# New engine orders, warming transposes in five groups, latent values in pieces of 256 bytes, and ones stored early, in an attention and expert kernel

### Which function is being tuned?

```python
xn = layernorm(x)                                   # x: 8 x 512 x 256
# first branch: 16 heads of 16, keys and values from a latent of 64, rope on q and k
q = rope(xn @ Wq + bq); k, v = split((xn @ Wdown + bdown) @ Wup + bup); k = rope(k)
# softmax over the 16 heads g of the same token t, not over tokens:
att = softmax(einsum('bthd,btgd->bthg', q, k) / 4)
s = einsum('bthg,btgd->bthd', att, v) @ Wout + bout
# second branch: full attention over the 512 tokens, 16 heads of 16
q, k, v = split(xn @ W_qkv + b_qkv)
attn_out = softmax(q k^T / 4) v
gate = softmax(xn @ W_gate + b_gate)                # 8 experts, the top 2 kept
moe = sum over experts of (xn @ W_experts[e] + b[e]) * kept gate
out = x + s * silu(attn_out + moe)
```

### What was edited?

The single group of 30 warming transposes becomes five groups of 22, 6, 6, 6 and 6, put at different places in TensorE's order. Some GpSimd steps (building the strip, the halved bias, three weight splits) now wait for named VectorE steps (`BEHIND`). The latent values' DRAM buffer and `v_rel` have the tile number q innermost, so that a piece of the load is 16 x 4 numbers (256 bytes) where it was 16 (64 bytes). `onesf`, which stores the rows of ones for the later pairs into `fk`, moves from behind the third set's rows of maxima to behind the first `stA`. The orders of all five engines are new. The old orders are in the listing above; of the new ones the beginnings are shown.

```diff
-WARM = (30,)
+WARM = (22, 6, 6, 6, 6)
...
 PE_ORDER = """
-warm.0@0 tr.0@0 tr.1@1 tr.2@2 vg.1@3 vg.0@0 vg.3@2 vg.2@3 xs.1@45 qk.0@2 lat@3 xs.0@45 qk.1@0 sel.0.0@2 sel.0.1@1 qk.2@4 mk.1@5 mv.1@2 sel.1.0@3
-sel.1.1@0 mv.0@4 qk.3@1 S.0.2@67 S.0.0@45 S.1.1@23 mq.0@0 mk.0@6 mq.1@1 S.1.0@67 S.0.1@45 moe.3.0.0@23 gT@0 moe.3.0.1@23 S.0.3@01 moe.3.0.2@23 eb@4567
...
+warm.0@0 warm.1@0 tr.1@1 warm.2@0 tr.0@2 warm.3@0 tr.2@1 vg.1@0 vg.0@3 qk.0@2 vg.2@1 vg.3@4 qk.1@5 xs.1@01 qk.3@4 sel.1.0@5 sel.1.1@0 sel.0.0@1 lat@2
+S.0.2@01 S.0.1@45 S.0.3@67 mq.1@3 mq.0@0 sel.0.1@2 qk.2@3 S.0.0@45 mk.0@2 mk.1@1 xs.0@67 mxT.0@0 S.1.3@45 gT@3 mv.0@2 mv.1@1 eb@4567 moe.2.0.0@03
+S.1.1@67 moe.2.0.1@03 moe.3.0.0@12 S.1.0@45 S.1.2@67 moe.3.0.1@12 moe.2.0.2@03 S.2.2@45 moe.2.0.3@03 moe.3.0.2@12 moe.0.0.0@67 S.3.2@45 moe.3.0.3@12
+moe.0.0.1@67 mxT.1@0 moe.0.0.2@67 T.0.1@45 moe.0.0.3@67 moe.0.1.0@01 S.2.0@45 moe.0.1.1@01 S.2.3@23 moe.0.1.2@01 S.3.0@45 T.0.3@67 moe.0.1.3@01
+moe.3.1.0@23 S.3.1@67 moe.3.1.1@23 S.3.3@45 moe.3.1.2@23 T.1.1@67 T.0.0@01 moe.3.1.3@23 moe.1.0.0@45 T.1.0@01 moe.1.0.1@45 S.2.1@67 moe.1.0.2@45
...
 ACT_ORDER = """
-k_rq k_rk xn.0 xn.1 wh.2 xn.2 xn.3 xh.1 xh.0 wh.3 xh.2 wh.1 v.1 v.0 v.3 wh.6 v.2 xe.1 wh.5 qh.0 ge wh.4 lh xe.0 qh.1 se.0.1 se.0.0 qh.2 wh.9 mke.1
...
+k_rq xn.1 xn.0 xh.1 wh.2 xn.3 xn.2 xh.0 xh.2 v.1 wh.4 v.0 wh.3 wh.1 v.2 v.3 qh.0 wh.5 qh.1 xe.1 ge qh.3 se.1.0 se.0.0 se.1.1 lh k_rk wh.7 mqe.1 wh.6
+se.0.1 qh.2 mqe.0 mke.1 mke.0 xe.0 gc wh.9 ebc.1 ebc.0 wh.8 ex.0.1@0 sc.0.0 sc.0.1 ex.0.3@1 sc.0.2 sc.0.3 ex.0.0@2 ex.1.1@3 ex.1.0@4 ex.1.2@5 sc.1.0
...
 DVE_ORDER = """
-st.0 st.1 sh.0 st.2 sh.1 sh.2 wl.2 xl.1 xl.0 wh.0 xl.2 wl.0 lg.1 lg.3 lg.0 wl.3 wl.1 lg.2 ga ql.0 gc1 ll wl.5 ql.1 gc2 ql.2 gc3 wl.4 mve.0 mve.1
...
+st.0 st.1 sh.0 sh.1 st.2 sh.2 xl.1 wl.2 wh.0 wl.0 xl.0 xl.2 wl.1 wl.3 lg.0 lg.3 lg.2 lg.1 ga ql.0 ql.1 gc1 wl.4 gc2 ql.3 mx.0.2 ll gc3 wl.5 mx.0.1
+mx.0.3 mx.0.0 ql.2 mx.1.3 m1.0 m2.0 mve.0 mve.1 mx.1.1 mx.1.0 mx.1.2 mx.2.2 md.2.0 mx.3.2 md.3.0 m1.1 m2.1 md.3.1 md.2.1 mx.2.0 mx.2.3 mx.3.0 mx.3.1
...
 POOL_ORDER = """
-k_ident k_hot k_far k_vone k_half k_iota rs.0 k_ones k_swap rs.1 k_vones k_cone rs.2 k_strip k_onecol k_pick wl.6 k_bias wl.9 wl.7 wl.8 rwk ad.0.1
-stB.1.1 stB.0.1 ad.0.2 rwq stB.0.0 k_sums ad.0.3 ae.0 stB.1.0 ad.1.1 vrl ad.1.2 ad.1.3 ae.1 hb.0 hb.1 xa.0 hb.2 xa.1 xa.2 hb.3.0 xa.3.0 hb.3.1 xa.3.1
+k_vone k_iota k_ident k_onecol k_hot k_half rs.0 rs.1 k_vones k_ones k_cone rs.2 k_swap k_far k_strip k_bias wl.7 wl.6 wl.8 wl.9 rwq stB.1.1 stB.0.1
+ad.0.1 stB.0.0 rwk ad.0.2 stB.1.0 ad.0.3 ae.0 k_sums k_pick ad.1.1 vrl ad.1.2 ad.1.3 ae.1 hb.0 xa.0 hb.1 hb.2 xa.1 xa.2 hb.3.1 xa.3.1 hb.3.0 xa.3.0
 """
 SP_ORDER = """
-x.0 x.1 x.2 ld.2 ld.3 ld.0 ld.1 ld.6 ld.5 ld.4 ld.9 ld.8 rowb ld.7 stA.0.1 stA.1.1 stA.1.0 ebl vst stA.0.0 mkd row.0 mqd row.1 row.2 onesf xag wol
-lrow row.3 row.4 smv onv out.1 out.0 out.2 out.3
+x.0 x.1 x.2 ld.2 ld.0 ld.1 ebl ld.4 ld.3 ld.5 ld.8 rowb ld.6 ld.7 ld.9 stA.0.0 stA.0.1 onesf stA.1.1 stA.1.0 mqd row.0 mkd row.1 vst row.2 wol xag
+lrow row.3 row.4 smv onv out.3 out.2 out.0 out.1
...
+BEHIND = {('k_strip',): [('sh', 0), ('sh', 1), ('sh', 2)], ('k_bias',): [('gc3',)], ('wl', 7): [('gc3',)], ('wl', 8): [('gc3',)], ('wl', 9): [('gc3',)]}
 UNITS = {op[1:]: int(word.partition("@")[2]) for op, word in zip(ORDERS["act"], ACT_ORDER.split()) if op[0] == "ex"}
 
 
@@ -225,7 +227,7 @@
         def sem(name):
             return ctx.enter_context(nc.semaphore(name))
 
-        v_dram = nc.dram_tensor("v_dram", [T, D], F32, kind="Internal").ap()
+        v_dram = nc.dram_tensor("v_dram", [P, H, DH, TILES], F32, kind="Internal").ap()
 
 
         arena = ctx.enter_context(nc.sbuf_tensor("arena", [P, 52800], F32))
@@ -260,7 +262,7 @@
         gq = sb("gq", [P, GQ, P])
         gk = sb("gk", [P, GQ, P])
         v_one = sb("v_one", [P, TILES, H, DH + 1])
-        v_rel = sb("v_rel", [P, T // GT, DH + 1])
+        v_rel = sb("v_rel", [P, GQ, DH + 1, TILES])
         xT_hi = sb("xT_hi", [P, CH, T], F32R)
         xT_lo = sb("xT_lo", [P, CH, T], F32R)
         latent_at = free[0]
@@ -337,7 +339,8 @@
         ring_at = ([free[0] + 4096 * i for i in range(own)] + [w_at + 4096 * i for i in range(early)] + [experts_at + 4096 * i for i in range(late)])
         probs = [at(f"probs{i}", [P, 2, T], a) for i, a in enumerate(ring_at)]
 
-        v_sb = attn = x_in
+        attn = x_in
+        v_sb = x_in.rearrange("p t d -> p (t d)").rearrange("p (n d q) -> p n d q", n=H, q=TILES)
         psum = ctx.enter_context(nc.psum_tensor("psum", [P, 8, T], F32))
 
 
@@ -458,11 +461,11 @@
             if name == "vst":
                 on.wait_ge(*done("mve", 0))
                 on.wait_ge(*done("mve", 1))
-                queue.dma_start(v_dram.rearrange("(t p) d -> p t d", p=P), v_sb[:]).then_inc(D_["v_stored"], 16)
+                queue.dma_start(v_dram, v_sb[:]).then_inc(D_["v_stored"], 16)
             if name == "vrl":
                 on.wait_ge(D_["v_stored"], 16)
                 for k in range(GT):
-                    queue.dma_start(v_rel[k::GT, :, 0:DH], v_dram.rearrange("(g t) (n d) -> t n g d", t=GT, d=DH)[k]).then_inc(D_["v_loaded"], 16)
+                    queue.dma_start(v_rel[k::GT, :, 0:DH, :], v_dram.rearrange("(g t) n d q -> t n g d q", t=GT)[k]).then_inc(D_["v_loaded"], 16)
             if name == "row":
                 n = i[0]
                 on.wait_ge(*done("m2", n))
@@ -669,7 +672,7 @@
                     on.wait_ge(*done("mex", s, 1))
                     for n in range(4):
                         for q in range(4):
-                            last = pe.matmul(psum[32 * q:32 * q + DH + 1, BANKS[name, s][0], P * n:P * n + P], v_rel[:, GQ * q + 4 * s + n, :],
+                            last = pe.matmul(psum[32 * q:32 * q + DH + 1, BANKS[name, s][0], P * n:P * n + P], v_rel[:, 4 * s + n, :, q],
                                              mp[:, s % 2, q, P * n:P * n + P], start=True, stop=True)
                 if name == "on":
                     on.wait_ge(*done("rec"))
@@ -956,7 +959,7 @@
                     on.wait_ge(D_["rowb_in"], 16)
                     for n in range(len(X_SETS)):
                         on.wait_ge(*done("tr", n))
-                    last = dve.tensor_tensor(v_sb[:, 2 * k:2 * k + 2, :], by_tile(bank("mv", k)),
+                    last = dve.tensor_tensor(v_sb.rearrange("p n d q -> p q (n d)")[:, 2 * k:2 * k + 2], by_tile(bank("mv", k)),
                                              rowb[:, R_MV:R_MV + D].unsqueeze(1).broadcast_to([P, 2, D]), ALU.add)
                 if name == "mx":
                     j, q = i
@@ -1049,6 +1052,8 @@
                 on.wait_ge(semaphore, n)
 
             def step(name, *i):
+                for other in BEHIND.get((name, *i), ()):
+                    on.wait_ge(*done(*other))
                 if name == "k_ident":
                     after(pool.memset(ident[:], 0.0), inner["j_ident"], 1)
                     last = pool.affine_select(out=ident[:], in_=ident[:], compare_op=ALU.not_equal, fill=1.0, base=0, pattern=[[-1, P]], channel_multiplier=1)
@@ -1083,7 +1088,7 @@
                 if name == "k_vone":
                     last = pool.memset(v_one[:, :, :, DH:DH + 1], 1.0)
                 if name == "k_vones":
-                    last = pool.memset(v_rel[:, :, DH:DH + 1], 1.0)
+                    last = pool.memset(v_rel[:, :, DH, :], 1.0)
                 if name == "rs":
                     two = x_tiles(*i)
                     on.wait_ge(*done("k_half"))
```

More of the change, by code:

```diff
@@ L89 @@
 PE_ORDER = """
-warm.0@0 tr.0@0 tr.1@1 tr.2@2 vg.1@3 vg.0@0 vg.3@2 vg.2@3 xs.1@45 qk.0@2 lat@3 xs.0@45 qk.1@0 sel.0.0@2 sel.0.1@1 qk.2@4 mk.1@5 mv.1@2 sel.1.0@3
-sel.1.1@0 mv.0@4 qk.3@1 S.0.2@67 S.0.0@45 S.1.1@23 mq.0@0 mk.0@6 mq.1@1 S.1.0@67 S.0.1@45 moe.3.0.0@23 gT@0 moe.3.0.1@23 S.0.3@01 moe.3.0.2@23 eb@4567
-mxT.0@0 moe.3.0.3@23 S.2.2@01 moe.2.0.0@67 moe.0.0.0@45 moe.2.0.1@67 moe.0.0.1@45 S.1.2@01 moe.2.0.2@67 S.3.0@23 moe.2.0.3@67 moe.0.1.0@01
-moe.0.0.2@45 S.1.3@23 moe.0.0.3@45 moe.0.1.1@01 mxT.1@6 moe.0.1.2@01 S.2.1@23 S.2.0@45 moe.0.1.3@01 moe.3.1.0@67 S.3.1@23 moe.3.1.1@67 T.0.2@45
@@ L94 @@
[L94 to L97, removed]
@@ L98 @@
-at.0@5 S.6.1@23 T.4.0@01 T.5.2@67 T.5.1@23 S.6.0@01 pv.1.0@4 T.4.1@67 T.5.3@01 S.6.3@23 mpv.3@5 S.7.0@67 T.2.2@23 T.5.0@01 pv.1.1@4 mxT.4@5 mst.2@0167
-pv.1.2@4 pv.2.0@5 T.4.2@01 T.4.3@23 mpv.2@6 pv.2.1@5 T.6.2@23 T.7.0@01 T.6.0@67 pv.1.3@4 pv.2.2@5 T.6.1@01 T.7.1@67 at.1@4 pv.2.3@5 pv.3.0@23 T.7.3@01
-T.7.2@67 T.6.3@45 pv.3.1@23 at.2@6 pv.3.2@23 on@0145 pv.3.3@23 at.3.0@4 at.3.1@5 wo.0@0 wo.1@4 wo.2@5 wo.3@0
+warm.0@0 warm.1@0 tr.1@1 warm.2@0 tr.0@2 warm.3@0 tr.2@1 vg.1@0 vg.0@3 qk.0@2 vg.2@1 vg.3@4 qk.1@5 xs.1@01 qk.3@4 sel.1.0@5 sel.1.1@0 sel.0.0@1 lat@2
@@ new lines @@
+ms.0@0123 T.1.2@67 moe.1.0.3@45 ms.1@2367 pv.0.0@4 mxT.2@5 ms.2@0167 T.0.2@23 pv.0.1@4 ms.3@0123 pv.0.2@4 moe.1.1.0@56 T.1.3@01 moe.1.1.1@56 S.6.2@23
```

(28 more changed lines are left out.)

### What did one profiled run look like?

How to read it: one execution, slowest core, us unless ns; L and a number is a source line. 1 busy time by engine, 2 the same in 40 slices (tenths; PEclk the granted TensorE clock), 3 DMA queues, 4 the chain that set the end, 5 groups by cost and what they waited for, 6 DMA issues and landing times.

```text
span 131.2 us, 2700 instructions; the slowest of 8 cores (121.5 to 131.2 us)
## 1 busy us (share of the span) xinstructions
PE 114.3 (87%) x1062; PEld 75.5 (58%) x1062; DVE 87.9 (67%) x155; ACT 78.2 (60%) x112; POOL 57.9 (44%) x92
## 2 busy tenths in 40 slices
PE   5956999977999999997986299999989999999880
PEld 5935988854657877575642047667742544345560
DVE  0277358899887999968999218896386621054792
ACT  5959299890722044658205055856996889898210
POOL 5669688087242309999993000083000002004660
PEclk9995599999999999999999855999995999999999
DMA  2999941234591591763887981000000000047004
GB/s 60 196 292 317 275 188 31 53 83 136 178 116 17 90 72 42 123 127 67 135 24 83 155 140 28 0 0 6 9 0 0 0 6 4 10 58 107 3 0 160
DMA packets 8800, 11.12 MB, mean 85 GB/s; under 512 B 1316, under 2 KB 6228, under 8 KB 8788
## 3 DMA queue, kind: packets, MB, share of 16 engines
q1 hardware_dynamic: 7956, 8.86, 31.1%
q0 software_dynamic: 832, 2.10, 11.1%
HBM read 5.79 MB, written 1.05 MB: 52 GB/s over the span
## 4 chain that ended last, share of the span: by engine, by line
PE 56%; DMA 14%; DVE 12%; ACT 6%; SPq 4%; issue 4%; POOL 1%; DVEq 0%
PE psum L599 12%; PE psum L617 11%; PE psum L520 10%; PE psum L636 8%; DMA fk<-ones 7%; PE psum L657 4%; DMA x_in<-in_x 4%; DVE negmax L965 4%; DMA fq<-mparts 3%; SPq L476 3%; DVE z L1018 3%; PE psum L672 2%; PE psum L686 2%; PE psum L622 2%; ACT mp L847 2%
## 5 line engine op out<-in xcount | busy, mean ns | idle before, releaser
L965 DVE TENSOR_REDUCE negmax<-psum 128x2 f32<-128x1024 f32 x32 | 38.1, 1221 | 13.1 <-PE psum L599 13.1
L823 ACT ACTIVATE probs<-psum 128x1024 f32<-128x1024 f32 x32 | 31.7, 1029 | 18.5 <-PE psum L599 18.3
L599 PE MATMUL psum<-fq,fk 50*128 50x512 f32 x64 | 14.8, 497 | 5.1 <-DMA fk<-ones 3.4
L617 PE MATMUL psum<-probs,v_one 128*17 128x512 f32 (+1 forms) x160 | 17.9, 555 | 0.1
L755 POOL TENSOR_TENSOR s_half<-th,rowb 128x256 f32<-128x256 f32 (+1 forms) x5 | 3.1, 622 | 31.2 <-DVE th L1031 31.2
L599 PE MATMUL psum<-fk,fq 48*128 48x512 f32 x64 | 14.7, 461 | 1.6 <-DVE x_in L959 1.5
L599 PEld LDWEIGHTS psum<-fq,fk 50*128 50x128 f32 x64 | 6.3, 202 | 14.6 <-ACT probs L823 4.8
L1128 POOL TENSOR_TENSOR w_lo<-w_raw,w_hi 128x1024 fp32r<-128x1024 f32 x4 | 10.1, 2518 | 7.6 <-ACT w_hi L782 7.6
L1156 POOL TENSOR_TENSOR acc<-acc,su 128x512 f32<-128x512 f32 x4 | 5.2, 1288 | 15.5 <-ACT su L834 15.4
L834 ACT ACTIVATE su<-psum,combine 128x256 f32<-128x256 f32 x16 | 6.3, 475 | 9.5 <-PE psum L636 9.4
L599 PEld LDWEIGHTS psum<-fk,fq 48*128 48x128 f32 x64 | 6.6, 200 | 7.2 <-issue 2.4
(11 more groups left out here) (144 smaller groups left out, 240.0 us busy)
## 6 DMA issues: line engine op xcount, KB each, us to landing
w_raw<-in_w SPq DMA_DIRECT2D x4, 512.0 KB, 10.4
w_raw<-in_w SPq DMA_DIRECT2D x4, 256.0 KB, 7.4
fk<-parts POOLq DMA_DIRECT2D x6, 128.0 KB, 3.7
fq<-parts POOLq DMA_DIRECT2D x6, 128.0 KB, 4.2
v_dram<-x_in SPq DMA_DIRECT2D x1, 512.0 KB, 3.2
rk<-mraw SPq DMA_DIRECT2D x4, 128.0 KB, 4.9
rq<-mraw SPq DMA_DIRECT2D x4, 128.0 KB, 4.8
v_rel<-v_dram POOLq DMA_DIRECT2D x8, 64.0 KB, 9.0
```

The costliest lines, as they stand in the source:

```text
L599: last = pe.matmul(slot(name, *i)[:, y, :], a[64 * y:64 * y + rows, j, P * tile:P * tile + P], b[64 * y:64 * y + rows, j, :], start=True, ...
L617: last = pe.matmul(psum[32 * h:32 * h + DH + 1, b, n], v_one[:, kt, 4 * g + h, :], unit[:, h % 2, n], start=(kt == 0), stop=(kt == TILES - 1))
L823: last = act.activation(probs[n][:], slot("T", j, kt), ACT.Exp, scale=SCALE)
L965: last = dve.tensor_reduce(negmax[:, first + q:first + q + each + 1:each], slot("S", j, q), AX, ALU.max, negate=True)
```

### How fast was the old version?

| what | value |
|---|---|
| times of 3 runs, us | 132.6, 133.6, 143.97 |
| median, us | 133.6 |
| the profiled execution's own time, us | 133.34 |
| its span (slowest core, 5), us | 131.2 |
| spans of the 8 cores, us | 121.5 to 131.2 |
| TensorE busy | 114.3 us, 87% of the span |
| VectorE, ScalarE, GpSimd busy, us | 87.9, 78.2, 57.9 |
| packets by DMA, bytes | 8800, 11.12 MB |

### What happened to the run time?

New time over old: 0.905, so faster.

The changed kernel took 120.66 us (median of 4 runs, 120.38 to 120.8) against 133.66 us for the kernel before (132.6 to 143.97): a ratio of 0.905, 95% interval 0.899 to 0.911. The 128.9 us of the prediction and its range, 125.3 to 133.0 us, lie above it. The ratio leaves out the run of 143.97 us, one of the slow executions that lie well above the fastest of the same kernel.

The account below looks back on a forecast made before the run. The prediction took TensorE to bound the kernel, late where it runs dry or has the lower clock, both near 70 us. Its sum was 133.6 - 3.5 (transfers) - 1.0 (warming) - 0.5 (VectorE) + 0.3 (strided write) = 128.9 us, range 125.3 to 133.0.

Parts of the forecast that it names:

- TensorE bounds the kernel: Whole kernel: TensorE busy for 87% of the slowest core's span, late where it runs dry or at the lower clock.
- the transfers near 65 us: Rows of ones issued beside eight loads of latent values; early ones and larger loads were to gain 3.5 us.
- the ones' early place: Near 65 us: issuing the ones early, with larger loads, should remove TensorE's wait; no separate size given.
- 4 us at the lower clock: From 76 to 80 us the granted clock is 0.50, 1.2 GHz; about 2 us of it to be regained.
- the maxima's rows: Set 2's row, called minima, travels the same crowded queues and remains, so 3.5 us of 5.4 is counted.
- The 3.7 us of weight loads: Near 70 us: 3.7 us more of issue in TensorE's weight loads while it idles for the ones.
- the 3.4 us of wait: Near 70 us: TensorE idles 3.4 us for the ones; about all of it was to go.
- VectorE gains at most 0.5 us: VectorE's short steps: losing GpSimd's company there was to gain at most 0.5 us.
- the new orders nothing: The engines' new orders were counted as zero, with a wide error.
- warming gives 1.0 us: At the start, clock 0.50 from 11 to 14 us: warming saves some 2.5 us, most given back, 1 us counted.
- the strided write costs VectorE about 0.3 us: VectorE's strided write of latent values was to cost perhaps 0.3 us.
- The way to the other side: New order puts another late transfer ahead of TensorE: idle 3 us, 1.2 GHz again, 136.5 us; slower given 0.12.

### Why was the prediction wrong?

The kernel became faster, as forecast, but by 13.0 us and not by 4.7. The main cause of the outcome: TensorE no longer runs dry in two places, near 28 us and near 70 us, and so no longer drops to 1.2 GHz behind either. Near 28 us it waited for a VectorE write that came late because VectorE's short steps `gate`, `topf` and `pick` (8 or 32 columns) were stretched beside GpSimd's subtractions. Near 70 us it waited for the rows of ones, sent beside slow loads of the latent values. In the kernel before the two places strike different cores:

| core | steps at 1.8 us or more | clock, 30 to 35 us | wait for the ones, us | clock, 75 to 80 us | span, us |
|---|---|---|---|---|---|
| 3 | `pick` | 1.00 | none | 1.00 | 121.5 |
| 4 | `pick` | 1.00 | 0.5 | 1.00 | 122.8 |
| 0 | `pick` | 1.00 | 0.4 | 1.00 | 123.1 |
| 6 | all three | 0.66 | 1.0 | 1.00 | 125.4 |
| 1 | `pick` | 0.66 | 1.1 | 1.00 | 125.8 |
| 2 | all three | 0.66 | 2.8 | 0.66 | 128.6 |
| 7 | all three | 0.51 | 2.6 | 0.78 | 130.0 |
| 5 | `pick` | 1.00 | 3.4 | 0.50 | 131.2 |

Core 6 near 28 us (us, busy us of TensorE, its weight loads, VectorE, ScalarE and GpSimd, granted clock, DMA share, GB/s):

```profile
25.00:30.00 5.00, 1.63 (x7) 0.58 (x6) 4.90 (x9) 1.17 (x2) 2.62 (x2) 1.00 0.31 80
...
30.00:32.00 2.00, 1.97 (x6) 1.44 (x7) 2.00 (x3) 0.00 (x0) 0.00 (x0) 0.62 0.52 187
32.00:34.00 2.00, 2.00 (x7) 1.56 (x6) 2.00 (x2) 0.00 (x0) 0.00 (x0) 0.52 0.67 205
```

The slowest core lost its time near 70 us and kept its clock near 28; the quickest three kept it in both places. In the changed kernel no core drops in either place, and all end between 117.2 and 118.5 us. As the kernel ends with its slowest core, a cure of one place alone shows little. From the kernel before (133.7 us), the new orders with GpSimd held behind VectorE's short steps gave 129.2 us (one run of five 126.3), and the larger pieces, early ones and warming without them gave 130.2 us; the latter with GpSimd held back gave 125.0 us; with the new orders as well, 120.7 us. Taken out of the changed kernel one at a time, the new transfers are worth 7.8 us, the new orders 4.3, the warming groups 1.3 and GpSimd's waits nothing.

- That TensorE bounds the kernel and is slowest where it runs dry or has the lower clock: right. In the changed kernel it is busy 92% of the span and the slowest core's mean granted clock is 0.994, where it was 0.935.
- That the transfers near 65 us are cured and give 3.5 us: right in kind, mis-sized. Undoing the larger pieces and the ones' early place in the changed kernel costs 7.8 us. The small pieces take 7.4 to 9.0 us to land where the large ones take 3.2 to 5.7. One core of eight that has to wait for the ones does 0.65 us of work in 5 us and then works at 1.2 GHz until about 82 us, and ends at 126.3 us where an undisturbed core of the same execution ends at 117.8. The prediction counted 4 us at the lower clock; on the slowest core of the kernel before it was 0.50 from 75 to 80 us and a mean of 0.62 from 80 to 82. It then took some back for the maxima's rows, which the prediction calls minima; with large pieces those are not late, and nothing is to be taken back. The 3.7 us of weight loads named beside the 3.4 us of wait are the same idle time, ended at 74.7 us; the sum rightly used one of them.
- That the ones' early place does part of this: only with small pieces. With large ones, storing them late again left the time at 120.46 us; with small ones the early place saves 4.7 us.
- That VectorE gains at most 0.5 us from GpSimd's absence, and the new orders nothing: this is the step that failed. No term of the sum stood for TensorE's wait near 28 us, and the two together made the 9.6 us between 130.2 and 120.7. `pick` took 2.28 us beside a GpSimd subtraction on all eight cores of the kernel before and 0.19 us without it. In the old order this chain stands ahead of the write of the latent values, for whose bank TensorE waits, in the kernel before, 1.5 us on the cores with `pick` alone stretched and 3.3 us on those with all three. Holding GpSimd back was worth 5.3 us (130.2 to 125.0) in a kernel where all three are stretched on all eight cores; in the kernel before that is so on three cores, and its price there was not measured. The Trainium skill, "SBUF — State Buffer", section "Who interferes with whom", says that VectorE and GpSimd share a pair of ports which one instruction holds to its end, and that a `tensor_tensor` with both inputs in SBUF contends with GpSimd's reads. The trace agrees: `pick` ended 0.05 us after the subtraction that had begun before it.
- The new orders gave the last 4.3 us (125.0 to 120.7), and they keep the same steps apart without any explicit wait: with the waits taken out the changed kernel took 120.25 us. Which moves in the orders carry these 4.3 us was not parted.
- That warming gives 1.0 us: near, in the new orders. Without the extra groups the changed kernel took 121.9 us, 1.3 us more, and had a granted clock of 0.66 in 10 to 15 us; the intervals of the two overlap. In the old orders it may have cost time: the cores with the full clock from 10 to 15 us (three in the kernel before, all eight with the warming groups) are just those that have all three steps stretched. No run has warming alone.
- That the strided write costs VectorE about 0.3 us: it is 0.8 us, two writes of about 1.08 us that were 0.68 us. In the new order no matmul waits for it; in the old one it is ahead of TensorE.
- The way to the other side, a late transfer that stops TensorE again, did not come: no wait for the ones or the maxima's rows is in the changed kernel's chain.

Behind all of this is one omission. The trace showed the stretched steps (a step on 32 columns at 2.28 us) and TensorE's idle time near 28 us before the change, and the sum was made from the one wait of the slowest core near 70 us. With that wait gone the next places set the time, first near 28 us; and a gap that costs TensorE its clock costs a second time.

### What carries over to other kernels?

Look in the timeline for a short VectorE instruction whose time is that of a GpSimd instruction beside it, and follow what waits behind it: three such steps of 0.2 us, at about 2 us each, were worth 5.3 us of the kernel here. On a kernel that ends with its slowest core, compare the cores of one execution first; where some keep the clock and others lose it at the same place, that wait is worth about the whole distance between them (8.5 us here, and 7.8 measured), not its own length of 5.2. When two gaps each cost the clock, a cure of one alone can show about a third of the gain (3.4 and 4.5 of 13.0 us here), so try the parts together. And see whether a cure moves another place: here the kernel with warming and new transfers had the stretched steps on eight cores instead of three.

### What did the runs show of the hardware?

- VectorE and GpSimd: `gate`, `topf` and `pick`, 8 or 32 columns each, took 1.87, 1.86 and 2.28 us while GpSimd subtracted 1024 columns (2.34 to 2.42 us), and 0.19, 0.17 and 0.19 us in the changed kernel.
- Loads of 64 KB by the GpSimd queue in pieces of 64 bytes landed in a median 7.4 to 9.0 us; in pieces of 256 bytes, the same bytes in 3.2 to 5.7 us. GpSimd needed 0.78 us to issue each in the old layout and 0.57 us in the new. The Trainium skill, "DMA: Bandwidth & Descriptors", section "Why small descriptors are slow (HBM only)", says that each packet carries a fixed cost in the DMA engine, and each descriptor 32 bytes of metadata that joining descriptors into packets doesn't save. The trace counts 832 packets on the GpSimd queue with either size, so a cost per packet doesn't by itself account for the difference; a cost per descriptor would agree in direction, with four times as many pieces, and no run here shows the cost of one.
- VectorE's write of 512 columns from PSUM took 0.68 us to adjacent places and 1.08 us to places 16 bytes apart.
- TensorE's clock: after stretches with 2.15 us (25 to 30 us, old orders) and 0.65 us (70 to 75 us, old transfers) of work in 5 us, the granted clock was 0.50 in the next 5 us, 1.2 GHz. The work in such a stretch doesn't tell it alone: in the kernel before, core 1 worked 4.01 us from 25 to 30 us and had 0.59 from 30 to 34, and core 5 worked 3.84 us and kept 1.00.
